# Experts' output products: four fp32 matmuls replaced by twelve fp16 matmuls on split operands

### What does this kernel compute?

```python
def _L1_ffn_ref(x, centroids, Wp, bp, W1, b1, W2, b2):      # x: 4 x 512 x 128; 8 experts, hidden 512
    ...                                                      # routing_logits from hyperbolic distances
    top_v, top_i = jax.lax.top_k(routing_logits, TOP_K)      # TOP_K = 2
    top_w = jax.nn.softmax(top_v, axis=-1)
    comb = jnp.sum(jax.nn.one_hot(top_i, E, dtype=x.dtype) * top_w[..., None], axis=2)
    h = jax.nn.gelu(jnp.einsum('bnd,edf->bnef', x, W1) + b1, approximate=False)
    y = jnp.einsum('bnef,efd->bned', h, W2) + b2
    return jnp.einsum('bne,bned->bnd', comb, y)
```

### What was edited?

The GELU values and the second weights are each split into a high and a low fp16 part (the weights scaled by 256), and each fp32 output matmul becomes three fp16 matmuls: high by high, high by low, low by high. The weights are loaded into the staging area of the first weights and split in period 1: ScalarE makes the high part and scales the rest in place, GpSimd subtracts. For the slot tiles ScalarE computes GELU twice from PSUM, once in fp32 and once in fp16, and VectorE (GpSimd for the first tiles of batch 2 and the last of it) subtracts the two; three buffers instead of two, and "down" follows two tiles behind "up" instead of one. For the dense experts the high part is a second GELU on ScalarE (20 chunks) or a copy on VectorE (12 chunks), the low part a subtraction on VectorE (21 chunks) or GpSimd (11). Hidden products use four banks instead of two, six of them come first, and output products follow their hidden products by three more steps. The last expert's four tiles have a bank and a signal each.

```diff
+    return steps + [("down", end - 2), ("down", end - 1)]      # slot_steps: "down" k - 2 after "up" k
-    2: [((4, "outputs"), 6), ((4, "attention"), 2), ((4, "norm3"), 11), ((4, "projected"), 45)],
+    2: [((3, "values"), 1), ((4, "outputs"), 4), ((4, "attention"), 3), ((4, "norm3"), 8), ((4, "third"), 3),
+        ((4, "projected"), 45)],
...
+CHUNKS = EXPERTS * CH
+HIGH_ON_VECTOR = [n for n in range(CHUNKS) if n >= 2 * CH and n % 2]
+LOW_ON_POOL = [n for n in range(CHUNKS) if n < 2 * CH or n >= 5 * CH and n % CH == CH - 1]
+LATE = 6
...
         def hidden_bank(n):
-            return bank(0 if n % 2 else 5)
+            return bank(n % 4)
+        def y_bank(e, t):
+            return bank((7, 4, 5, 0)[t] if e == EXPERTS - 1 else 6 + e % 2)
...
             # GpSimd
+            def low_output_weights():
+                for e in range(EXPERTS):
+                    pool.wait_ge(s_ew2, 2 * (e + 1))
+                    nc.gpsimd.tensor_tensor(ew2_lo[:, e], ew2_raw[:, e], ew2_hi[:, e], ALU.subtract).then_inc(s_ew2_lo, 1)
...
+            slot_lows(DENSE - 1, range(early_tiles))
             square(DENSE)
+            slot_lows(DENSE - 1, range(early_tiles, SLOT_TILES))
+            dense_lows(n for n in LOW_ON_POOL if n < 2 * CH)
             gather(DENSE - 1)
+            dense_lows(n for n in LOW_ON_POOL if n >= 2 * CH)
...
             # ScalarE: gelus
                     if e >= 2:
-                        wait(act, y_mm, 0, e - 1)
+                        wait_lows(act, n - 2 * CH)
...
+                    if n in HIGH_ON_SCALAR:
+                        if e >= 2:
+                            wait(act, y_mm, 0, TILES * (e - 1))
+                        nc.scalar.activation(dense_hi[:, at], hidden_bank(n), ACT.Gelu, bias=eb1[:, n:n + 1],
+                                             scale=1.0 / W1_SCALE).then_inc(high_act.sem, 1)
+            def output_weights(e):
+                if e == 0:
+                    act.wait_ge(s_exp_w2, 16)
+                nc.scalar.activation(ew2_hi[:, e], ew2_raw[:, e], ACT.Copy, scale=W2_SCALE).then_inc(s_ew2, 1)
+                nc.scalar.activation(ew2_raw[:, e], ew2_raw[:, e], ACT.Copy, scale=W2_SCALE).then_inc(s_ew2, 1)
...
             # ScalarE: slots_at, "up"
+                        made = slot_bank(m, k).rearrange("p (c k) -> p c k", c=CH)
+                        nc.scalar.activation(slot_hidden[:, k % 3], made, ACT.Gelu,
+                                             scale=1.0 / W1_SCALE).then_inc(slot_g.sem, 1)
+                        if k >= 3:
+                            wait(act, slot_y, m, k - 2)
...
+                        nc.scalar.activation(slot_g_hi[:, k % 3], made, ACT.Gelu,
+                                             scale=1.0 / W1_SCALE).then_inc(slot_g.sem, 1)
...
             # VectorE
+            def slots_at(p, point):
+                m, work = SLOTS_AT.get((p, point), (0, ()))
+                for kind, k in work:
+                    if kind == "up":
+                        wait(dve, slot_g, m, 2 * k + 2)
+                        nc.vector.tensor_tensor(slot_g_lo[:, k % 3], slot_hidden[:, k % 3], slot_g_hi[:, k % 3],
+                                                ALU.subtract).then_inc(slot_low[m].sem, 1)
+            def dense_halves(e):
+                for n in range(CH * e, CH * (e + 1)):
+                    at = n % (2 * CH)
+                    if n % CH == 0:
+                        wait(dve, y_mm, 0, TILES * (e - 1))
...
+            for e in range(2, EXPERTS):
+                dense_halves(e)
+                expert_adds(range(e - 2, e - 1))
+                if e == EXPERTS - 2:
+                    slot_adds(DENSE - 1)
+            expert_adds(range(EXPERTS - 2, EXPERTS))
...
             # TensorE: hidden_step
-                elif n >= 2:
-                    wait(pe, gelu, 0, n - 1)
+                elif n >= 4:
+                    wait(pe, gelu, 0, n - 3)
+                    wait(pe, high_act, 0, up_to_chunk(n - 4, HIGH_ON_SCALAR))
             # TensorE: output_step
+                    wait_lows(pe, CH * e + CH - 1)
...
                 for c in range(CH):
-                    mm = nc.tensor.matmul(bank(6 + e % 2)[:, t * D:(t + 1) * D],
-                                          dense_hidden[:, e % 2, c, t * P:(t + 1) * P], ew2[:, e, c],
-                                          start=(c == 0), stop=(c == CH - 1))
+                    g_high, g_low = (g[:, e % 2 * CH + c, t * P:(t + 1) * P] for g in (dense_hi, dense_lo))
+                    nc.tensor.matmul(dst, g_high, ew2_hi[:, e, c], start=(c == 0), stop=False)
+                    nc.tensor.matmul(dst, g_high, ew2_lo[:, e, c], start=False, stop=False)
+                    mm = nc.tensor.matmul(dst, g_low, ew2_hi[:, e, c], start=False, stop=(c == CH - 1))
+                mm.then_inc(y_mm.sem, 1)
...
             # TensorE: slots_at, "in" and "down"
-                            wait(pe, slot_g, m, k - 1)
+                            wait(pe, slot_g, m, 2 * (k - 1))
...
-                        wait(pe, slot_g, m, k + 1)
+                        wait(pe, slot_low[m], 0, k + 1)
...
+                            nc.tensor.matmul(dst, g_high, w_high, start=(c == 0), stop=False)
+                            nc.tensor.matmul(dst, g_high, w_low, start=False, stop=False)
+                            mm = nc.tensor.matmul(dst, g_low, w_high, start=False, stop=(c == CH - 1))
...
-            expert_steps(range(CH), range(0))
-            expert_steps(range(CH, late), range(late - CH))
+            expert_steps(range(LATE), range(0))
             weight_transposes(DENSE)
+            expert_steps(range(LATE, 2 * CH), range(1))
             bias_products(DENSE)
-            expert_steps(range(late, CH * EXPERTS), range(late - CH, CH * (EXPERTS - 1)))
-            expert_steps(range(0), range(CH * (EXPERTS - 1), CH * EXPERTS))
+            expert_steps(range(2 * CH, CHUNKS), range(1, TILES * EXPERTS))
```

More of the change, by code:

```diff
@@ L52 @@
 W1_SCALE = 256.0
+W2_SCALE = 256.0
 CONV_SCALE = 256.0
@@ L106, in slot_steps @@
             steps.append(("in", k + 1))
-        if k > first:
-            steps.append(("down", k - 1))
-    return steps + [("down", end - 1)]
+        if k - 2 >= first:
+            steps.append(("down", k - 2))
+    return steps + [("down", end - 2), ("down", end - 1)]
 EARLY = 8
@@ L141, in copies_first, with up_to_chunk @@
     return work
-LATE = 3
+CHUNKS = EXPERTS * CH
+HIGH_ON_VECTOR = [n for n in range(CHUNKS) if n >= 2 * CH and n % 2]
+LOW_ON_POOL = [n for n in range(CHUNKS) if n < 2 * CH or n >= 5 * CH and n % CH == CH - 1]
+LATE = 6
 BIT_STEPS = 26
+def up_to_chunk(n, chunks):
+    return sum(k <= n for k in chunks)
+HIGH_ON_SCALAR = [n for n in range(CHUNKS) if n not in HIGH_ON_VECTOR]
+LOW_ON_VECTOR = [n for n in range(CHUNKS) if n not in LOW_ON_POOL]
 class Signal:
@@ L311, in build @@
         comb_t = sb("comb_t", [EXPERTS, SEQ])
[L312 to L319, removed]
+        hidden = sb("hidden", [P, EXPERTS * HIDDEN])
+        ew1_raw = hidden[:]
+        ew2_raw = hidden[:].rearrange("p (e c d) -> p e c d", e=EXPERTS, c=CH)
+        slot_hidden = hidden[:, 0:3 * HIDDEN].rearrange("p (r c k) -> p r c k", r=3, c=CH)
+        y_rows = hidden[:, 3 * HIDDEN:5 * HIDDEN].rearrange("p (r j d) -> p r j d", r=2, d=D)
+        slot_g_hi, slot_g_lo = (hidden[:, at * HIDDEN // 2:(at + 3) * HIDDEN // 2].bitcast(F16).rearrange(
+            "p (r c k) -> p r c k", r=3, c=CH) for at in (10, 13))
+        dense_hidden = probs[:, 0:2 * CH]
+        dense_hi, dense_lo = (probs[:, at:at + CH].rearrange("p n t -> p (n t)").bitcast(F16).rearrange(
+            "p (n t) -> p n t", n=2 * CH) for at in (2 * CH, 3 * CH))
         ps = ctx.enter_context(nc.psum_tensor("ps", [P, 8 * 512], F32))
@@ L479, in build @@
         slot_h = sig("slot_hidden_product", SLOT_TILES)
-        slot_g = sig("slot_gelu", SLOT_TILES)
+        slot_g = sig("slot_gelu_and_high", 2 * SLOT_TILES)
+        slot_low = [sig(f"slot_gelu_low{m}", SLOT_TILES) for m in range(DENSE)]
         slot_y = sig("slot_output_product", SLOT_TILES)
@@ L488, in wait, with wait_lows @@
             eng.wait_ge(signal.sem, signal.at(b, k))
+        def wait_lows(eng, n):
+            wait(eng, low_pool, 0, up_to_chunk(n, LOW_ON_POOL))
+            if up_to_chunk(n, LOW_ON_VECTOR):
+                wait(eng, low_dve, 0, up_to_chunk(n, LOW_ON_VECTOR))
         block = ctx.enter_context(nc.Block())
@@ L568, in _ @@
             zero_slots()
-            for b in range(1, BATCH):
+            load_next(1)
+            sp.wait_ge(s_ew1_lo, 1)
+            sp.dma_start(ew2_raw, moe_w2.rearrange("e (c p) d -> p e c d", p=P)).then_inc(s_exp_w2, 16)
+            for b in range(2, BATCH):
                 load_next(b)
@@ L686, in residual, with slot_lows, dense_lows @@
                                         ALU.add).then_inc(x2b_out.sem, 1)
+            def low_output_weights():
+                for e in range(EXPERTS):
```

(74 more changed lines are left out.)

74 lines of the change are left out of this document (51 added, 23 removed).

### What did one profiled run look like?

How to read it: one execution, slowest core, us unless ns; L and a number is a source line. 1 busy time by engine, 2 the same in 40 slices (tenths; PEclk the granted TensorE clock), 3 DMA queues, 4 the chain that set the end, 5 groups by cost and what they waited for, 6 DMA issues and landing times.

```text
span 545.2 us, 10180 instructions
## 1 busy us (share of the span) xinstructions
PE 485.9 (89%) x3677; PEld 278.7 (51%) x3677; DVE 341.4 (63%) x1088; ACT 270.5 (50%) x468; POOL 100.7 (18%) x111
## 2 busy tenths in 40 slices
PE   6799788997789999899998999799779889999996
PEld 2233333342234534234434888247657539877786
DVE  7894878849668888987987526136994323610232
ACT  1356153771673564574467355746343674454342
POOL 5000320003021010345010500081114140014000
PEclk9899989999899999999999799899968999999899
DMA  6690100002000002003000111210011410011000
GB/s 186 184 295 12 55 2 0 1 1 55 2 1 0 1 1 56 1 10 102 2 2 0 36 45 36 72 35 6 20 45 35 112 54 20 22 37 39 1 20 20
DMA packets 31975, 22.17 MB, mean 41 GB/s; under 512 B 5672, under 2 KB 28472, under 8 KB 31928
## 3 DMA queue, kind: packets, MB, share of 16 engines
q1 hardware_dynamic: 29528, 17.90, 11.6%
q0 software_dynamic: 1536, 3.15, 2.0%
q10 hardware_dynamic: 864, 0.47, 0.3%
HBM read 13.98 MB, written 7.54 MB: 39 GB/s over the span
## 4 chain that ended last, share of the span: by engine, by line
PE 58%; DVE 28%; ACT 9%; issue 3%; DMA 1%; ACTq 0%; DVEq 0%
PE ps L1868 8%; DVE q_feat L1437 7%; PE ps L1805 7%; PE ps L1712 6%; ACT probs L830 3%; PE ps L1644 3%; PE ps L1894 3%; PE ps L1900 2%; PE ps L1792 2%; PE ps L1793 2%; PE ps L1878 2%; PE ps L1795 2%; PE ps L1794 2%; PE ps L1849 2%; PE ps L1852 2%
## 5 line engine op out<-in xcount | busy, mean ns | idle before, releaser
L1437 DVE TENSOR_REDUCE q_feat<-ps 128x6 f16<-128x924 f32 (+1 forms) x96 | 93.6, 1015 | 40.7 <-PE ps L1894 30.4
L830 ACT ACTIVATE probs<-ps 128x1024 f32<-128x1024 f32 x80 | 77.8, 1026 | 18.0 <-PE ps L1852 11.5
L1644 PE MATMUL ps<-ones,ident 128*128 128x512 f16 x206 | 57.4, 399 | 6.1 <-DVE minus_round L1063 4.8
L1805 PE MATMUL ps<-ew,hidden 128*128 x360 | 53.3, 296 | 0.0
L1805 PEld LDWEIGHTS ps<-ew,hidden 128*128 128x128 f32 x360 | 46.7, 204 | 1.8 <-issue 1.0
L1792 PE MATMUL ps<-tile_hot,eb_rows 128*128 128x128 f16 x180 | 40.9, 227 | 3.1 <-ACT slot_t L752 3.1
L1793 PE MATMUL ps<-slot_t,ew_hi 128*128 128x128 f16 x180 | 41.1, 228 | 0.1
L752 ACT ACTIVATE slot_t<-ps 128x256 f16<-128x256 f16 x45 | 17.2, 383 | 48.0 <-PE ps L1779 47.9
L1794 PE MATMUL ps<-slot_t,ew_hi 128*128 128x128 f16 x180 | 40.9, 227 | 0.0
L1795 PE MATMUL ps<-slot_t,ew_lo 128*128 128x128 f16 x180 | 40.9, 227 | 0.0
L820 ACT ACTIVATE q_op<-ps 128x512 f16<-128x512 f16 x32 | 19.0, 593 | 43.2 <-PE ps L1915 43.2
(11 more groups left out here) (307 smaller groups left out, 894.9 us busy)
## 6 DMA issues: line engine op xcount, KB each, us to landing
slot_rows<-slots_in SPq DMA_DIRECT2D x9, 256.0 KB, 3.4
slots_out<-hidden SPq DMA_DIRECT2D x9, 256.0 KB, 2.3
hidden<-moe_w_dram SPq DMA_DIRECT2D x1, 2048.0 KB, 9.2
slots_in<-slot_rows SPq DMA_DIRECT2D x2, 960.0 KB, 8.1
x_in<-x_dram SPq DMA_DIRECT2D x4, 256.0 KB, 2.8
out_dram<-y_sum SPq DMA_DIRECT2D x4, 256.0 KB, 2.2
slot_rows<-slots_in SPq DMA_DIRECT2D x3, 192.0 KB
slots_out<-hidden SPq DMA_DIRECT2D x3, 192.0 KB, 2.1
```

The source lines that it names most:

```text
L830: nc.scalar.activation(probs[:, slot:slot + 2, :], bank(2 * (k % 2), 2).rearrange("p (c t) -> p c t", c=2), ACT.Exp).then_inc(exped[l].sem, 1)
L1437: nc.vector.tensor_reduce(shift[:, :, h0:h0 + n], scores.rearrange("p s (h k) -> p s h k", k=KEYS), AX_X, ALU.max, negate=True).then_inc(m ...
L1644: nc.tensor.matmul(bank(i), ident16[:], ones16[:].unsqueeze(1).broadcast_to([P, TILES, P]), start=True, stop=True)
L1805: mm = nc.tensor.matmul(slot_out_bank(m, k)[:, at:at + D], slot_hidden[:, k % 2, c], ew2_flat[:, c * D:][:, bass.ds(first_of[m, k], D)], s ...
```

### What were the times without the change?

| | before |
|---|---|
| median of 3 runs | 547.44 us |
| profiled execution, its own time | 547.33 us |
| profiled execution, span | 545.2 us |
| TensorE matmul busy | 485.9 us (89%) |
| VectorE busy | 341.4 us (63%) |
| ScalarE busy | 270.5 us (50%) |
| GpSimd busy | 100.7 us (18%) |
| slot tiles of batch 2 and dense experts | from about 449 us to the end |

### What did the forecast say?

The prediction took TensorE to bound most of the stages touched. From 547.4 us it took off 7 (dense experts) and 4 (batches 0 and 2) and added 3 (batch 1) and 0.5 (weight split): 540 us, range 530 to 551.

### What happened to the run time?

Change in run time: +1.4%.

The changed kernel took 554.75 us (median of 4 runs, 553.79 to 557.17) beside 548.02 us before (median of 4): a ratio, taken over the means, of 1.0139 with a 95% interval of 1.0086 to 1.0191. It is slower by about 7 us, where 540 us was forecast. The profiled execution after took 554.67 us, its span is 552.8 us.

A forecast was written before the change was run, and what follows sets the result against it.

The forecast's parts named there:

- The dense experts, 7 us gained: 32 dense output products: 7.4 us saved on TensorE's path, 7 us net after extra GELUs, low halves and a later start.
- Batches 0 and 2, 4 us gained: Slot tiles of batches 0 and 2: 4 us gained, ScalarE's loop about 1.9 us, TensorE's falling from about 2.05 to 1.8.
- The sum: Whole kernel: 547.4 - 7 - 4 + 3 + 0.5 = 540 us.
- the opposite outcome: Whole kernel slower instead of faster, about 556 us, with TensorE waiting on buffers and its clock falling; slower had chance 0.18.
- Batch 1's subtractions on VectorE's chain, 3 us lost: Batch 1: low halves precede the second query in VectorE's order; about four subtractions of 0.7 us, 3 us lost.
- The output product of a slot tile at 0.66 us: Output product as twelve fp16 matmuls, starting 0.055 us apart: 0.66 us instead of 0.89, saving 0.23 us.
- gross gain of 10.4 us in the slot tiles: 45 slot tiles: 10.4 us gross saving from faster output products, of which little was expected to stay.
- The split of the weights, 0.5 us lost: Splitting the second weights in an earlier period: ScalarE and GpSimd work, 0.5 us lost.
- The strongest way to the other side, 556 us: Dense experts and slot tiles: longer GELU-to-product chain stalls TensorE, clock falls, dense gain goes, slots lose 0.2 us a tile.

### Why was the prediction wrong?

The kernel became slower, 554.75 us against 548.02, where 540 was forecast. The main cause is the work that the split of the GELU values gives ScalarE, VectorE and GpSimd in the slot tiles: with the second GELU and the subtraction both left out, everything else as changed, the kernel took 543.04 us, 11.7 us less. The second GELU is the larger part: left out alone it took 547.73 us, 7.0 us less; the subtraction left out alone, 550.12 us, 4.6 us less; in batch 2 GpSimd's subtractions held up VectorE, and TensorE waited 1.74 us for it there, not at all without them. A smaller third cost is the weights' addresses, which TensorE's queue computes from registers: with them known beforehand the kernel took 552.75 us, 2.0 us less, and 539.0 us instead of 543.04 where GELU and subtraction were left out too.

- **The dense experts, 7 us gained: the amount was right.** Their stage went from 60.0 to 53.4 us, and with only them changed the kernel took 541.26 us. A step of one hidden and one output product went from 1.53 to 1.32 us, so 32 steps make about 7 us. What stood beside it came near to cancelling, and that is in part luck: before, TensorE waited 1.34 us for VectorE's sum and then ran some 3 us at the lower clock (0.53), which is gone; after, it waits 1.56 us ahead of the first output product and 2.39 us near the end, both for GpSimd's subtractions of 1.15 to 1.16 us.
- **Batches 0 and 2, 4 us gained: the step that failed.** It counted the second GELU as free, since ScalarE's loop of 1.9 us a tile would fit beside TensorE's, which was to fall from 2.05 to 1.8 us. They lost 5.7 us instead: batch 0's stretch, from the first to the last of its 15 tiles, went from 35.4 to 37.9 us and batch 2's, from its first tile to the dense experts, from 36.6 to 39.8 us. Both halves of the step were wrong. In batch 0 and at the end of batch 1, where the tiles run among VectorE's maxima, ScalarE's loop is not alone: the copy of the transposed slots that the next product needs stands in its order behind both GELUs and whatever else is due, and TensorE stood still. And TensorE's loop did not fall: the last tiles of batch 2 were 2.21 to 2.33 us apart, 2.00 to 2.11 before, with no wait in its rows. The register addresses are the cause (below): with one GELU and no subtraction these tiles were still 2.19 to 2.30 us apart, with the addresses alone known beforehand 1.94 to 2.07. With neither the second GELU nor the subtraction the two stretches took 35.3 and 37.7 us, still no gain; with the addresses known beforehand as well 34.9 and 33.8 us, a gain of 3.4 us (single traces).
- **The sum had no term for batch 1's last seven tiles and TensorE's clock there.** The clock stood only among the reasons for the opposite outcome. In these tiles, in period 3, a wait of 1.44 us for that copy was followed by 9 us at the lower of TensorE's two clocks (1.2 of 2.4 GHz); over the seven tiles the granted clock was 0.79 before the change, 0.67 with both GELUs and the subtraction, 0.69 with both GELUs alone, and 0.82 with one GELU, with or without the subtraction. That stretch and the scores behind it lost 4.0 us.
- **Batch 1's subtractions on VectorE's chain, 3 us lost: the amount was right, the cause only in part.** The stretch that holds the second query went from 70.3 to 73.4 us. With one GELU the subtraction makes the difference, 75.0 us with it and 70.5 without; but with both GELUs the stretch takes 72.5 us without the subtraction too, so the second GELU alone costs some 2 us there.
- **The output product of a slot tile at 0.66 us: wrong there.** In the last six tiles of batch 2 it took 0.90 to 1.05 us (0.92 from 487.19 to 488.11), about as long as the 0.95 to 0.99 us of the four fp32 matmuls. Eight address computations of 0.032 us stand among the twelve matmuls, and 8 x 0.032 = 0.26 us is the difference of 0.92 and 0.66. With addresses known beforehand the product took 0.67 us. So most of the gross gain of 10.4 us in the slot tiles was never there. Time was lost besides: the product of the first weights behind it, whose addresses come from registers too, took 1.12 to 1.22 us in these tiles, and 0.89 to 0.96 before in five of the last six.
- **The split of the weights, 0.5 us lost: not seen.** The run with only the dense experts changed pays for it too and took 541.26 us, 6.8 us under the kernel before, about what the dense stage gained.
- **The strongest way to the other side, 556 us** (longer chains make TensorE wait for buffers, its clock falls, the dense gain goes and a slot tile loses 0.2 us), came near the time by part of its reasons and in part by luck. The last tiles of batch 2 did lose some 0.2 us each, but through the addresses, and the clock did fall. But the dense gain did not go, and TensorE did not wait for the bank that the GELUs read: its idle time ahead of the transposes, which need that bank, was 1.7 us before and 1.3 us after.

What stays open: how the 7 us of the second GELU divide between TensorE's waits themselves and the lower clock behind them. TensorE's waits for the slot copies came to 6.1 us in the whole kernel with two GELUs and 4.1 us with one, subtraction or not, so 2 us are such waits. The same 3985 matmuls kept it busy for 487.9 and 485.3 us with two GELUs and 478.5 and 479.2 with one, so more seems to lie in slower matmuls than in that wait; but these are single traces, and no run here held the clock while the waits stayed.

### What carries over to other kernels?

An engine's mean share of work is no licence to add to it: ScalarE was 50% busy, but what counted was that a short copy that TensorE needs next came to stand behind the added instruction. Price an addition by what waits behind it in that engine's order, and let every new wait of TensorE carry the chance of some microseconds at the lower clock. And before replacing one long matmul by three short ones, ask what else the queue must do for each: addresses from registers cost at most 0.1 us in a product of four fp32 matmuls here, and 0.26 us in one of twelve fp16 ones, and the product behind it became longer as well.

### What did the runs show of the hardware?

GpSimd's subtraction held up VectorE in the tiles of batch 2. From the timeline after the change (start us, us):

```profile
486.46 1.19 POOL L743 TENSOR_TENSOR hidden<-hidden 128x512 f16<-128x512 f32 x1 [1.13 <-ACT hidden L862]
...
486.67 1.02 DVE L1311 TENSOR_SCALAR r<-r 128x32 f32<-128x32 f32 x1
...
487.73 0.19 DVE L1312 TENSOR_TENSOR r<-c_rest,r 128x32 f32<-128x32 f32 x1
```

The instruction on L1311 took 0.18 us before the change and 1.02 us here, and it ended as GpSimd's did (487.65 and 487.69). It is one of ten: ten of VectorE's instructions between 470 and 499 us ended 0.01 to 0.05 us after one of these subtractions, nine of them at 0.99 to 1.13 us where their like take 0.16 to 0.19. The Trainium skill, "GPSIMD Engine Reference", section 1. Specifications, says that GpSimd shares its SBUF interfaces with VectorE, and that instructions of VectorE with two SBUF inputs or in a 2-port mode contend. The trace agrees for two inputs: a multiplication of two small tensors (L1303) took 1.07 us and ended with GpSimd's subtraction, at 485.36 and 485.33 us. Whether L1311, which reads one tensor, ran in such a mode is not shown. Here it stretched the routing of the last batch, and before that its normalisation, which TensorE waits for:

```profile
475.03 0.66 PE L1803 MATMUL ps<-ident,xn 128*128 128x128 f32 x4 [1.74 <-DVE xn L1532]
```

In VectorE's chain ahead of it two instructions (L1112 and L1117) took 1.10 and 1.13 us. With the subtractions of the slot tiles left out and both GELUs kept, they took 0.16 us each and TensorE did not wait there.
